# Decoder recurrence: a loop body of two steps instead of four, and the alignment multiplied out on GpSimd

### Which function is being tuned?

```python
def step(carry, tgt):
    s, c, alpha = carry
    f = lax.conv_general_dilated(alpha, conv_w, (1,), 'SAME', dimension_numbers=('NCH', 'OIH', 'NCH'))
    e = jnp.einsum('a,bta->bt', va, jnp.tanh(enc_proj + (s @ Wa_s.T)[:, None, :] + jnp.einsum('bft,af->bta', f, Wa_f) + ba))
    e = jnp.where(mask, e, jnp.float32(-1e+30))
    alpha_new = jax.nn.softmax(e, axis=1)[:, None, :]
    g = jnp.einsum('bt,btd->bd', alpha_new[:, 0], hbatch)
    ...
    rec = tgt @ L_ys.T + s @ L_ss.T + g @ L_gs_w.T + L_gs_b
    ig, fg, cg, og = jnp.split(rec, 4, axis=1)
    c_next = _sig(fg) * c + _sig(ig) * jnp.tanh(cg)
    s_next = _sig(og) * jnp.tanh(c_next)
    return ((s_next, c_next, alpha_new), y)
```

### What does the change do?

The constant `U5`, the steps in one pass of the loop, goes from 4 to 2, on all engines: 63 iterations of four halves, and two steps behind the loop. The tile `rin` then holds two steps, and one DMA and one semaphore for each group take the place of two. The product of exponentials and reciprocal moves from VectorE to GpSimd, behind a new semaphore `ri_ready`; ScalarE's scaling of the filters waits for that semaphore instead of `al_ready`.

```diff
-U5 = 4
+U5 = 2
...
                     for g in range(G5):
-                        for h in range(2):
-                            sp.dma_start(rin[g][0:128:4, 2 * h:2 * h + 2, :],
-                                         rin_d[g, :, :, 2 * h:2 * h + 2, :].rearrange("q b n u -> (q b) n u")).then_inc(rin_in[h][g], 16)
+                        sp.dma_start(rin[g][0:128:4, :, :],
+                                     rin_d[g, :, :, 0:U5, :].rearrange("q b n u -> (q b) n u")).then_inc(rin_in[g], 16)
...
-                        if u % 2 == 1 and not isinstance(n, int):
+                        if u == U5 - 1 and not isinstance(n, int):
 
                             sp.wait_ge(rec_ready[g], n + 1)
-                            sp.dma_start(rin[g][0:128:4, u - 1:u + 1, :],
-                                         rin_d[g, :, :, bass.ds(n + U5 - 1, 2), :].rearrange("q b n u -> (q b) n u")).then_inc(rin_in[u // 2][g], 16)
+                            sp.dma_start(rin[g][0:128:4, :, :],
+                                         rin_d[g, :, :, bass.ds(n + 1, U5), :].rearrange("q b n u -> (q b) n u")).then_inc(rin_in[g], 16)
...
+                    def align(g, n):
+                        pool.wait_ge(ri_ready[g], n + 1)
+                        pool.tensor_tensor(al[g][:, :], ex[g][:, :], ri[g][:, :].broadcast_to([P, P]), ALU.mult).then_inc(al_ready[g], 1)
 
                     def half(g, n, o, m, u, more):
                         pool.wait_ge(at_ready[g], n + 1)
                         put(ah, diag(at[g]), n, BG * g).then_inc(hist_a[g], 1)
                         pool.wait_ge(st_ready[g], n + 1)
                         put(sh, states(g), n, BG * g).then_inc(hist_s[g], 1)
+                        if not isinstance(m, int) or m <= LAST:
+                            align(o, m)
...
-                            act.wait_ge(al_ready[g], n)
+                            act.wait_ge(ri_ready[g], n)
                         act.activation(fs[g][:, :], F[g], ACT.Identity, scale=ri[g][:, 0:1]).then_inc(f_kept[g], 1)
...
-                    def align(link, g, n):
+                    def invert(g, n):
                         dve.wait_ge(exp_done[g], n + 1)
-                        link(dve.reciprocal(ri[g][:, :], sm[g][:, :]))
-                        dve.tensor_scalar(al[g][:, :], ex[g][:, :], ri[g][:, 0:1], None, ALU.mult).then_inc(al_ready[g], 1)
+                        dve.reciprocal(ri[g][:, :], sm[g][:, :]).then_inc(ri_ready[g], 1)
```

More of the change, by code:

```diff
@@ L1674, in stage_decoder @@
             (at_ps, at_ready, r_sum, rec_ready, t_ps, gates_done, cc_done, tc_done, st_ready, sw_ps, sw_ready, filled0, filled1,
-             f_ps, f_kept, conv_ps, added, th_done, e_ps, e_max, exp_done, al_ready, ex_out, hk_in, rin_lo, rin_hi, hist_a, hist_s) = (
+             f_ps, f_kept, conv_ps, added, th_done, e_ps, e_max, exp_done, ri_ready, al_ready, ex_out, hk_in, rin_in, hist_a, hist_s) = (
                 psems(n) for n in "at_ps at_ready r_sum rec_ready t_ps gates_done cc_done tc_done st_ready sw_ps sw_ready filled0 filled1 "
-                "f_ps f_kept conv_ps added th_done e_ps e_max exp_done al_ready ex_out hk_in rin_lo rin_hi hist_a hist_s".split())
+                "f_ps f_kept conv_ps added th_done e_ps e_max exp_done ri_ready al_ready ex_out hk_in rin_in hist_a hist_s".split())
             R = [ps[:, 4 + g, 0:P] for g in range(G5)]
@@ L1686, in stage_decoder @@
             filled = [filled0, filled1]
-            rin_in = [rin_lo, rin_hi]
             def hankel(g):
@@ L1774, in half @@
                         put(sh, states(g), n, BG * g).then_inc(hist_s[g], 1)
+                        if not isinstance(m, int) or m <= LAST:
+                            align(o, m)
                     pool.wait_ge(set_up, SETUP)
+                    align(0, 0)
                     steps(pool, half)
@@ L2003, in half @@
                         dve.wait_ge(r_sum[g], n + 1)
-                        dve.wait_ge(rin_in[u // 2][g], 16 * state["it"] + 16)
+                        dve.wait_ge(rin_in[g], 16 * state["it"] + 16)
                         dve.tensor_tensor(rec[g][:, :], R[g], rin[g][:, u, :], ALU.add).then_inc(rec_ready[g], 1)
@@ L2017, in half @@
                         if front:
-                            align(link, o, m)
+                            invert(o, m)
                         dve.wait_ge(tc_done[g], n + 1)
@@ L2033, in _ @@
                     top(0, 0)
-                    align(link, 0, 0)
+                    invert(0, 0)
                     def start(it):
                         state["it"] = it
-                        state["link"] = Chain(dve, dve_seq, 1 + it * 2 * U5 * 3)
+                        state["link"] = Chain(dve, dve_seq, it * 2 * U5 * 2)
                     steps(dve, half, start)
```

### What does the profiler show before the change?

The page is one execution under the profiler, slowest core; times in us unless marked ns, Lnnn a source line. Parts: engine busy times, 40 slices in busy tenths (PEclk is TensorE's granted clock), DMA queues, the critical chain, the costliest instruction groups (busy, mean ns, idle before and its releaser), DMA issues. The chain is left out here.

```text
span 4238.4 us, 108554 instructions
## 1 busy us (share of the span) xinstructions
PE 3342.0 (79%) x43122; PEld 2256.4 (53%) x43122; DVE 2233.0 (53%) x5373; ACT 1575.0 (37%) x3966; POOL 502.1 (12%) x1854
## 2 busy tenths in 40 slices
PE   6546488444599999995988888888888888865998
PEld 4424155222377776662546666666666666632554
DVE  2665767588655555552225444555545545554443
ACT  2221244344322222221125555555555555532222
POOL 0000511233200000000000000000000000023232
PEclk8566699767799999997999999999999999975888
DMA  2000020200100000001013222233322323311000
GB/s 91 3 3 10 3 42 7 82 0 0 42 1 0 0 0 0 0 0 50 20 44 85 80 80 80 81 84 85 85 81 80 85 80 84 85 34 46 25 25 30
DMA packets 279044, 181.62 MB, mean 43 GB/s; under 512 B 14320, under 2 KB 267840, under 8 KB 278608
## 3 DMA queue, kind: packets, MB, share of 16 engines
q1 hardware_dynamic: 275920, 172.57, 13.8%
q0 software_dynamic: 2752, 3.18, 0.5%
HBM read 164.98 MB, written 13.90 MB: 42 GB/s over the span
## 5 line engine op out<-in xcount | busy, mean ns | idle before, releaser
L1830 PE MATMUL ps<-de_hg,st_at 128*32 128x128 f32 x16384 | 566.4, 291 | 0.3 <-DVE st_at L1992 0.3
L1830 PEld LDWEIGHTS ps<-de_hg,st_at 128*32 128x32 f32 x16384 | 462.0, 117 | 41.8 <-issue 7.4
L1895 ACT ACTIVATE st_th<-ps,st_sw 128x128 f32<-128x128 f32 x1024 | 291.9, 368 | 363.1 <-PE ps L1802 363.1
L1975 DVE TENSOR_TENSOR st_th<-ps,st_sw 128x512 f32<-128x512 f32 x256 | 176.9, 691 | 169.8 <-PE ps L1802 169.8
L1768 POOL COPY de_ah<-st_at 128x8 f32 (+1 forms) x256 | 50.6, 198 | 1684.6 <-DVE st_at L1992 1684.6
L1791 PE MATMUL ps<-st_hk,st_cwt 112*32 112x128 f32 x4096 | 165.2, 278 | 96.8 <-DMA st_hk<-padded_alignments 94.7
L1247 PEld LDWEIGHTS ps<-sa_xt,w_wq 128*128 128x128 f32 x2048 | 234.4, 193 | 11.5 <-issue 9.7
L1247 PE MATMUL ps<-sa_xt,w_wq 128*128 128x128 f32 x2048 | 237.7, 277 | 2.4 <-DVE sa_ident L1460 1.3
L1318 PE MATMUL ps<-sa_wo,sa_ct 128*128 128x512 f32 x512 | 226.5, 601 | 13.1 <-issue 13.1
L2230 PE MATMUL ps<-rf_wb,rf_sp 128*128 128x512 bf16 x768 | 211.4, 442 | 1.3 <-DVEq L2350 1.3
L1802 PE MATMUL ps<-st_fs,st_waf 32*128 32x128 f32 x4096 | 201.3, 314 | 11.9
(11 more groups left out here) (410 smaller groups left out, 6462.9 us busy)
## 6 DMA issues: line engine op xcount, KB each, us to landing
st_hk<-padded_alignments SPq DMA_DIRECT2D x254, 448.0 KB, 3.6
X<-in_x_dram SPq DMA_DIRECT2D x16, 512.0 KB, 9.5
out_dram<-X SPq DMA_DIRECT2D x16, 512.0 KB, 2.7
w_wq<-in_Wq_perm_dram SPq DMA_DIRECT2D x1, 4096.0 KB
sa_wo<-in_Wo_perm_dram SPq DMA_DIRECT2D x1, 4096.0 KB, 14.3
gate_inputs<-dp_ro SPq DMA_DIRECT2D x16, 256.0 KB, 2.3
st_rin<-gate_inputs SPq DMA_DIRECT2D x128, 32.0 KB, 3.3
rf_wf<-in_weightT_dram SPq DMA_DIRECT2D x8, 512.0 KB, 3.8
```

Source lines behind the costliest of these rows:

```text
L1830: ins = pe.matmul(R[g][32 * q:32 * q + 32, :], at[g][:, b, :], hg[:, BG * g + b, q * P:(q + 1) * P], start=False, stop=(b == BG - 1), tile ...
L1895: ins = act.activation(th[g][:, b, :], sums(g, 0)[:, b // 2, (b % 2) * P:(b % 2 + 1) * P], ACT.Tanh, bias=sw[g][:, b:b + 1])
L1975: dve.tensor_tensor(th[g][:, 4:8, :].rearrange("p (k s) n -> p k s n", s=2), sums(g, 1).rearrange("p k (s n) -> p k s n", s=2), sw[g][:, 4 ...
```

### How long did it take before?

| what | value |
|---|---|
| median of three runs | 4241.89 us |
| the profiled execution, its time | 4240.18 us |
| its span | 4238.4 us |
| busy in the span: PE / DVE / ACT / POOL | 79% / 53% / 37% / 12% |
| transposes of the alignment (L1841) between 2300 and 3650 us | 222, so one half takes 6.08 us |
| matmul records in one half of the decoder (28501 over 223 halves) | 128, and as many weight loads |
| self-attention, 1300 to 1850 us: matmul records, all lines | 3866, in which L1247 has 1408 of its 128 for each tile (11 tiles) |
| L1987, the multiplication on DVE, and L1986, the reciprocal | 0.287 us and 0.159 us |
| L936 on POOL, a TENSOR_TENSOR of 128x1024 | 2.332 us |

### What happened to the run time?

The kernel now needs 4.3% less time.

The changed kernel takes 4063.88 us (median of four runs, 4058.15 to 4068.74), against 4241.36 us for the kernel before: a ratio of 0.9574, 95% interval 0.9548 to 0.9600, or 177.5 us less.

What follows compares the result with a forecast made beforehand. The prediction took TensorE's order of work to pace the recurrence. From 4242 us it took 141 us for thirty-one loop turns and added 6 us for the GpSimd product's delay: 4107 us, range 4065 to 4160 us.

Steps and rivals of the forecast that it cites:

- this mechanism: TensorE's loop in the recurrence: code read again every pass, 27 issue waits, 93.2 us; the halved body stays resident, stalls go.
- The reason it gave: TensorE's new body has 512 matmul records against 1024, fewer than self-attention's about 700, whose queue moved nothing.
- the price of one turn: TensorE's loop turn: two halves take 15.46 us instead of 10.91, a loss of 4.55 us; thirty-one turns are 141 us.
- The handover to GpSimd: Before the alignment's transpose: 0.2 to 0.4 us more, mostly taken off the Hankel matrix wait; 6 us allowed.
- The way to the other side: TensorE's shorter body is not kept either: 63 turns at 4.55 us, about 4394 us; chance 0.06 of slower by over 0.5%.

### Why was the prediction right in direction and too small in size?

**The main cause.** Before, TensorE's loop body of four steps was too long to stay resident. It was read again from memory in each pass: 345 packets of program code in the whole program, about ten for each pass of the loop. The packets come all along the pass (5 in the 32 us from 2443 to 2475), but TensorE stood still only where its loop turns back: 30 times, 3.45 us on average, with "issue" as the only reason, 103.6 us in all. The body of two steps stays resident: 37 packets, and no such stall although its loop turns back 62 times, so the jump back alone doesn't cost it. With only TensorE's loop shortened, everything else left as it was, the kernel took 4051.41 us against 4262.12 us beside it, 210.7 us less, where the whole change took 199.2 us off. The prediction named this mechanism: the body is read again at each turn, a body of half the length stays, the stalls go. The reason it gave held too: the loop body of self-attention, of about 1,400 matmul and weight-load records, turned without one packet, and the new one has 1,024. With eight steps in a pass of TensorE's loop there were 14 stalls of the same length for 30, and the kernel took 4156.61 us, 105.5 us less than the kernel before.

The Trainium skill, in "Runtime: NRT & Kernel Launch", section "Instruction fetch mechanics", says that a taken branch to code outside the engine's window costs a fetch, and that code comes in blocks of 16 KiB; 5.65 MB in 345 packets is 16.4 KB each, which agrees. The same section speaks of a window of two pages; two bodies here that are far longer than 512 instructions turned without a packet, so for TensorE the measurement decides against it. It also gives TensorE's buffer as 128 KiB, 2048 instructions; by that figure the body of four steps, 2,048 such records and its waits, just doesn't fit, which is an estimate that agrees with what the runs did.

**The step that failed: the price of one turn, 4.55 us, and so 141 us for 31.** It was read from a single turn: the two halves around it took 15.46 us, against 10.91 us for two ordinary halves of the same pass. The runs show 6 to 7 us a turn in its place. On the two traces the recurrence, from its first transpose of the alignment to its last, is 184.7 us shorter with TensorE's loop alone shortened (1543.85 against 1359.12), which is 6.2 us for each of 30 stalls; by the kernels' times it is 210.7 us, or 7.0 us each, and 105.5 / 16 = 6.6 us for the stalls that eight steps in a pass save. Three things were off. The turn that was read is a cheap one: the two halves at a stall take 16.00 us on average over all 30. The ordinary halves of the kernel before were not undisturbed: those just behind the turn take 5.81, 5.58 and 5.45 us, and only then do they come down to 5.2 to 5.4. And the turns are 30, not 31, as the last pass runs straight on into the unrolled steps and has no stall. Against the 5.35 us of the changed kernel's halves, the 60 halves at the stalls give 479.9 - 321.1 = 158.8 us and the other 195 give 20.3 us, together the 179.1 us by which the recurrence of the changed kernel is shorter. The forecast had 141 us for the first, and for the second no gain but a loss of 6 us.

**What the cost of a turn is made of.** From the pages of the kernel before, and then of the one with TensorE's loop alone shortened (busy us, share, instructions; of a group busy us, mean ns | idle time before it). The first trace is of the earlier runs, the second of the later ones; the recurrence of the changed kernel, traced in both, took 1364.80 and 1365.98 us.

```profile
PE 3342.0 (79%) x43122; PEld 2256.4 (53%) x43122; DVE 2233.0 (53%) x5373; ACT 1575.0 (37%) x3966; POOL 502.1 (12%) x1854
L1791 PE MATMUL ps<-st_hk,st_cwt 112*32 112x128 f32 x4096 | 165.2, 278 | 96.8 <-DMA st_hk<-padded_alignments 94.7
L1841 PE MATMUL ps<-identity,st_al 128*128 128x128 f32 x256 | 86.9, 340 | 119.1 <-issue 103.6
```

```profile
PE 3271.6 (81%) x43122; PEld 2192.7 (54%) x43122; DVE 2232.3 (55%) x5373; ACT 1575.2 (39%) x3966; POOL 502.0 (12%) x1854
L1791 PE MATMUL ps<-st_hk,st_cwt 112*32 112x128 f32 x4096 | 164.7, 278 | 82.5 <-DMA st_hk<-padded_alignments 79.0
```

The stalls are 103.6 us. TensorE's busy time falls by 70.4 us with not one matmul less. The wait for the Hankel matrix falls by 15.7 us. These three are the 189.8 us by which the two spans differ (4238.4 and 4048.6), and for each of 30 turns 3.45, 2.35 and 0.52 us. The forecast's 4.55 us held 3.42 us of stall, which was right, and 1.13 us of slow matmuls in the two halves, which is under half of what they cost on average; it had nothing for the Hankel matrix.

First the clock. In the kernel before, behind a stall of 3.42 us, the 16 matmuls of L1802 and the 32 of L1830:

```profile
2443.93 0.32 PE L1841 MATMUL ps<-identity,st_al 128*128 128x128 f32 x1 [3.42 <-issue]
2444.09 0.29 PE L1783 MATMUL ps<-st_sT,st_was 128*128 128x8 f32 x2
2444.30 1.24 PE L1802 MATMUL ps<-st_fs,st_waf 32*128 32x128 f32 x16
2445.47 1.94 PE L1830 MATMUL ps<-de_hg,st_at 128*32 128x128 f32 x32
...
2451.60 1.08 PE L1830 MATMUL ps<-de_hg,st_at 128*32 128x128 f32 x32
```

They take 1.24 and 1.94 us, and the same 32 take 1.08 us one half later. The granted clock from 2443.90 to 2447.40 us was 0.55 of 2.4 GHz, so mostly the level of 1.2 GHz; from 2402.30 to 2435.00 us, without a stall, it was 1.00. Over 2300 to 3500 us it was 0.94 before and 1.00 in the changed kernel.

Second, the echo through DRAM, which the 4.55 us left out. The exponentials come late after a stall, and in this pass their trip took longer too:

```profile
2449.99 0.57 SPq L1750 DMA_DIRECT2D padded_alignments<-st_ex  x1
2450.54 0.33 PE L1841 MATMUL ps<-identity,st_al 128*128 128x128 f32 x1
2453.15 0.31 SPq L1752 DMA_DIRECT2D st_hk<-padded_alignments  x1
...
2458.30 1.08 PE L1791 MATMUL ps<-st_hk,st_cwt 112*32 112x128 f32 x16 [3.53 <-DMA st_hk<-padded_alignments]
```

From the issue of the write of the exponentials to the issue of the read it takes 3.16 us (2449.99 to 2453.15; 1.64 us at 2439.60), and the convolution that needs the matrix waits 3.53 us. Behind this second standstill the clock is low again: 0.50 from 2459.00 to 2463.00 us. The pass is an extreme: 3.53 us is the longest such wait of the kernel before, where the longest is 1.4 us with TensorE's loop alone at two steps and 0.9 us in the changed kernel.

The slow trip goes with the reading of code. In the kernel before, 15 of the 254 writes took over 2 us to the issue of the read, and each had a packet of program code moving meanwhile; of the 41 writes without one, the slowest took 1.72 us. With TensorE's loop alone at two steps no write took longer than that. So re-reading the body costs a little beyond the stall. That the packets are what holds up the write is argued from this coincidence; no run moved them apart.

**The handover to GpSimd.** The forecast was a product of 0.29 us, 0.2 to 0.4 us more for the handover, and 6 us in all, since the transpose waits for the product in alternate halves only and the rest comes off the wait for the Hankel matrix; the 6 us had no working of their own. The delay was smaller: from the start of the reciprocal to a transpose that waits for the product it is 0.54 us before (2401.81 to 2402.35) and 0.69 us after (2404.57 to 2405.26), of which 0.11 us is the product itself, 0.399 us instead of 0.287. The 0.29 us had been worked out from a row eight times as long. That the wait alternates between product and Hankel matrix was right: in the changed kernel 82 of the 128 transposes of one group find TensorE idle for the product, and 6 of those of the other. How it comes out depends on the stalls. Without them, the kernel with the product on GpSimd and all loops at two steps took 11.5 us more than the one with only TensorE's loop shortened (6.9 us in the recurrences of the traces), near the 6 us. TensorE's wait for the product grew from 14.3 to 22.2 us there, and its wait for the Hankel matrix fell from 79.0 to 74.7 us, so about half of the growth came off that wait, where the forecast had most of the delay. With the stalls in place, the product alone on GpSimd took 15.5 us off (ratio 0.9957, interval 0.9940 to 0.9974). I can't say from these runs how the 11.5 us divide between the product and the other engines' shorter loops, nor why the move helps where the stalls are; an earlier scaling of the filters is possible, but wasn't isolated. Both are small beside the loop.

**The way to the other side.** The rival was that the shorter body is read again too, at 63 turns, and the kernel becomes slower. It did not come: between 2300 and 3600 us the queue of program code moved 4 packets in the changed kernel.

### What carries over to other kernels?

Where an engine's idle time is put down to "issue" in one long piece at each turn of a loop, and the instruction queue moves packets all the while, the body is too long to stay resident: shorten it until the packets stop, or, failing that, lengthen it so that there are fewer turns (here eight steps in a pass gained half of what two gained). The loops of the engines need not have the same length, since only semaphores tie them; shortening TensorE's alone gave more than the whole change. And price a stall from many whole passes, not from the two halves at one stall: the low clock and the late DMA chain went on costing time for several halves here. Here the halves of the same kernel that served as the undisturbed ones were themselves slowed.

### What did the runs show of the hardware that was not expected?

The update of the state on VectorE, `(to + 1) * tc` on 128x8, takes 0.310 us on average where the product is on GpSimd and 0.167 us otherwise. VectorE's groups, 2300 to 3500 us, with TensorE's loop alone shortened, and then in the changed kernel:

```profile
L2023 DVE SCALAR_TENSOR_TENSOR st_sT<-st_gt,st_tc 128x8 f32<-128x8 f32 x226 | 37.7, 167 | 0.0
```

```profile
L2027 DVE SCALAR_TENSOR_TENSOR st_sT<-st_gt,st_tc 128x8 f32<-128x8 f32 x224 | 69.4, 310 | 44.6 <-ACT st_tc L1923 44.6
```

The timeline of the changed kernel has the two side by side:

```profile
2404.81 0.40 POOL L1770 TENSOR_TENSOR st_al<-st_ex,st_ri 128x128 f32<-128x128 f32 x1 [3.92 <-DVE st_ri L1991]
2404.93 0.31 DVE L2027 SCALAR_TENSOR_TENSOR st_sT<-st_gt,st_tc 128x8 f32<-128x8 f32 x1 [0.20 <-ACT st_tc L1923]
```

The update starts 0.12 us into the product and ends 0.03 us behind it. In each of the three traces with the product on GpSimd 253 of the 254 updates look like this. The other one, at the start of the recurrence, begins just ahead of the product:

```profile
2207.18 0.17 DVE L2027 SCALAR_TENSOR_TENSOR st_sT<-st_gt,st_tc 128x8 f32<-128x8 f32 x1
2207.20 0.42 POOL L1770 TENSOR_TENSOR st_al<-st_ex,st_ri 128x128 f32<-128x128 f32 x1 [3.83 <-DVE st_ri L1991]
```

It takes 0.174 us, although the product starts 0.019 us behind it and runs beside it until it ends, and the product takes 0.416 us instead of 0.399. So in these traces the update is slowed where the product has started first, and not where the update has. The second case occurs once in each trace. The Trainium skill, in "GPSIMD Engine Reference", section "1. Specifications", says that GpSimd shares its SBUF interfaces with VectorE and contends with VectorE's instructions that have two SBUF inputs, as this one has; the rows agree with it.

The kernel before took 4241.36 us in the runs of the result and 4262.12 us in those of the experiments, the changed kernel 4063.88 and 4062.94 us. The kernel without stalls takes the same in both places, and the one with stalls differs by 21 us. What makes it slower there, the turns or something else, is open, as no trace of the kernel before was kept from the second place.
